# A graph-attention and product-key-memory kernel: 16 diagonals split over two engines, first choices reordered, gates between pieces of logits

### What does this kernel compute?

```python
x = x + graph_attention(layernorm(x), adj)      # 3327 rows of 128; 4 heads of 32; dense masked softmax
# product-key memory and causal attention, on layernorm(x), N = 3327, 8 heads:
scores = both halves of (x @ Wq_pk) against 128 keys each          # per row and head
s, rows = top16 of the sums of top16 + top16                       # 16 table rows per row and head
w = softmax(s)
k = sum_j w[j] * keys_table[rows[j]];  v = sum_j w[j] * values_table[rows[j]]
out = softmax(causal(q @ k.T)) @ v
x = x + out @ Wo
```

### What does the change do?

`SHARED = 4`, so the first `US = 32` units share their diagonals: ScalarE makes 8 (diagonals 0 to 7) and VectorE the other 8 in one instruction behind the weights. For these units ScalarE does its half right behind the exponentials of slot v instead of at the end, and makes all the slot's masks at the end. At the start, the weights of units 0 and 1 are made after the second and third choice instead of after all five. Where VectorE isn't collecting a pass, it makes one step's gates behind each piece of logits but the last, which concerns slots with two or three pieces (units 32 to 95).

```diff
+SHARED = 4
+    US = NH * SHARED
             def sum_rows(n):
                 if n.late:
-                    pe.wait_ge(diag_late, n.u - UA + 1)
+                    pe.wait_ge(diag_dve, n.u - UA + US + 1)
                 else:
-                    pe.wait_ge(diag_ready, n.u + 1)
+                    pe.wait_ge(diag_act, n.u + 1)
+                    if n.u < US:
+                        pe.wait_ge(diag_dve, n.u + 1)
...
-                for k in range(TOPK):
+                for k in range(TOPK // 2 if n.u < US else TOPK):
                     ins = nc.scalar.activation(diag[:, n.d, k, :], ident[:], ACT.Copy, scale=wts[:, n.ring, k:k + 1])
-                ins.then_inc(diag_ready, 1)
+                ins.then_inc(diag_act, 1)
...
-                if early_masks is not None:
+                shared = diag_for is not None and not diag_for.late and diag_for.u < US
+                if shared:
+                    diagonals(diag_for)
+                elif early_masks is not None:
                     mask_pairs(*early_masks)
...
-                if diag_for is not None and not diag_for.late:
+                if diag_for is not None and not diag_for.late and not shared:
                     diagonals(diag_for)
-                if late_masks is not None:
+                if shared and early_masks is not None:
+                    mask_pairs(early_masks[0], late_masks[1])
+                elif late_masks is not None:
                     mask_pairs(*late_masks)
...
                 for u in range(AHEAD):
                     weights(unit(u))
-                for u in range(2):
-                    diagonals(unit(u))
+                    if 1 <= u <= 2:
+                        diagonals(unit(u - 1))
...
-                if not n.late:
+                if not n.late and n.u >= US:
                     nc.vector.tensor_scalar(wts[:, b, :], wexp[:, b, :], wrec[:, b:b + 1], None, ALU.mult).then_inc(wts_ready, 1)
                     return
                 after(mark(nc.vector.tensor_scalar(wts[:, b, :], wexp[:, b, :], wrec[:, b:b + 1], None, ALU.mult)))
+                k0 = 0
+                if not n.late:
+                    dve.sem_inc(wts_ready, 1)
+                    k0 = TOPK // 2
                 if not (isinstance(n.u, int) and n.u < 2):
                     dve.wait_ge(kv_ps, n.u - 1)
-                nc.vector.tensor_tensor(diag[:, n.d, :, :], ident_ps.unsqueeze(1).to_broadcast([P, TOPK, P]),
-                                        wts[:, b, :].unsqueeze(2).to_broadcast([P, TOPK, P]), ALU.mult).then_inc(diag_late, 1)
+                nc.vector.tensor_tensor(diag[:, n.d, k0:TOPK, :], ident_ps.unsqueeze(1).to_broadcast([P, TOPK - k0, P]),
+                                        wts[:, b, k0:TOPK].unsqueeze(2).to_broadcast([P, TOPK - k0, P]), ALU.mult).then_inc(diag_dve, 1)
...
                     if c == 1 and diag_for is not None:
                         spread(diag_for)
+                    if c < first_gates:
+                        gate(steps_of(v)[c])
 
                 t, nch = n.t, chunks[n.t]
+
+                first_gates = 0
+                if v is not None and pass_before(v) is None:
+                    first_gates = min(nch - 1, len(steps_of(v)))
...
-                    for s in steps_of(v):
+                    for s in steps_of(v)[first_gates:]:
                         gate(s)
...
                 for u in range(AHEAD):
                     choose(unit(u))
-                spread(unit(0))
-                spread(unit(1))
+                    if 1 <= u <= 2:
+                        spread(unit(u - 1))
```

More of the change, by code:

```diff
@@ L417, in build @@
         wts_ready = sem("wts_ready")
-        diag_ready = sem("diag_ready")
-        diag_late = sem("diag_late")
+        diag_act = sem("diag_act")
+        diag_dve = sem("diag_dve")
         kv_ps = sem("kv_ps")
```

### What did one profiled run look like?

How to read it: one execution, slowest core, us unless ns; L and a number is a source line. 1 busy time by engine, 2 the same in 40 slices (tenths; PEclk the granted TensorE clock), 3 DMA queues, 4 the chain that set the end, 5 groups by cost and what they waited for, 6 DMA issues and landing times.

```text
span 4469.2 us, 73885 instructions
## 1 busy us (share of the span) xinstructions
PE 3898.0 (87%) x22455; PEld 3139.8 (70%) x22455; DVE 3499.1 (78%) x12682; ACT 2310.9 (52%) x6450; POOL 3154.1 (71%) x3340
## 2 busy tenths in 40 slices
PE   5476778778888888889799999999999999999999
PEld 4365666666767767667677777777777777777777
DVE  7787888888888888787687777877778777787773
ACT  4366666666767677676434334343343433434433
POOL 0476677777777767666777777777777777777774
PEclk8688888989999999999999999999999999999999
DMA  2355555555555555555433434334333343343332
GB/s 74 87 163 149 147 158 159 162 171 164 167 171 176 165 171 174 162 157 170 149 106 106 120 106 119 107 106 120 106 115 110 106 120 105 107 119 106 106 105 76
DMA packets 278315, 588.85 MB, mean 132 GB/s; under 512 B 60304, under 2 KB 161552, under 8 KB 276752
## 3 DMA queue, kind: packets, MB, share of 16 engines
q0 software_dynamic: 159744, 436.42, 33.6%
q1 hardware_dynamic: 118160, 147.55, 10.6%
HBM read 569.45 MB, written 14.29 MB: 131 GB/s over the span
## 4 chain that ended last, share of the span: by engine, by line
PE 51%; DVE 14%; POOL 14%; ACT 11%; issue 8%; DMA 1%; DVEq 0%; POOLq 0%; ACTq 0%
PE ps L747 22%; POOL big L598 14%; PE ps L784 10%; PE ps L769 9%; ACT big L959 6%; DVE big L1233 3%; PE ps L774 3%; PE ps L675 3%; PE ps L677 1%; ACT big L1021 1%; PE ps L761 1%; PE ps L734 1%; DMA big<-adj_cols 1%; ACT big L997 1%; DVE hit L1432 1%
## 5 line engine op out<-in xcount | busy, mean ns | idle before, releaser
L598 POOL DMA_INDIRECT big<-kv_table,row_no x3328 | 3152.2, 947 | 1229.2 <-issue 1029.2
L747 PE MATMUL ps<-big 128*128 128x256 f32 x6656 | 1576.5, 398 | 245.6 <-ACT big L959 162.8
L747 PEld LDWEIGHTS ps<-big 128*128 128x128 f32 x6656 | 1325.0, 201 | 487.8 <-ACT big L959 190.1
L1010 ACT ACTIVATE big<-big,nmax 128x512 f32<-128x512 f32 (+3 forms) x784 | 520.6, 665 | 614.1 <-DVE nmax L1491 613.9
L769 PE MATMUL ps<-big 128*128 128x512 f32 (+3 forms) x1568 | 729.8, 576 | 113.4 <-DVE big L1475 105.8
L1475 DVE TENSOR_SCALAR_CACHE_REDUCE big<-ps 128x512 f32<-128x512 f32 x576 | 398.1, 691 | 521.8 <-PE ps L769 510.8
L784 PE MATMUL ps<-big 128*128 128x128 f32 x5616 | 756.3, 279 | 46.9 <-ACT big L1021 37.8
L784 PEld LDWEIGHTS ps<-big 128*128 128x128 f32 x5616 | 682.0, 192 | 86.4 <-ACT big L1021 70.2
L1021 ACT COPY big<-ps 128x512 f32<-128x512 f32 (+3 forms) x784 | 413.3, 542 | 471.5 <-PE ps L774 470.9
L1233 DVE SCALAR_TENSOR_TENSOR big<-ps,neg_d,big 128x256 bf16<-128x256 f32 x1352 | 541.3, 475 | 62.2 <-ACT big L946 59.2
L769 PEld LDWEIGHTS ps<-big 128*128 128x128 f32 x1568 | 244.3, 193 | 367.4 <-DVE big L1475 357.3
(11 more groups left out here) (152 smaller groups left out, 4142.2 us busy)
## 6 DMA issues: line engine op xcount, KB each, us to landing
big<-adj_cols SPq DMA_DIRECT2D x325, 256.0 KB, 3.7
big<-kv_table,row_no POOLq DMA_INDIRECT x3328
kv_spill<-big SPq DMA_DIRECT2D x48, 256.0 KB, 4.7
big<-kv_spill SPq DMA_DIRECT2D x8, 1536.0 KB, 7.3
big<-kv_spill SPq DMA_DIRECT2D x8, 1280.0 KB, 6.9
big<-kv_spill SPq DMA_DIRECT2D x8, 1024.0 KB, 6.0
big<-kv_spill SPq DMA_DIRECT2D x8, 768.0 KB, 5.4
big<-kv_spill SPq DMA_DIRECT2D x8, 512.0 KB, 4.3
```

The lines of the kernel that those rows point to most:

```text
L598: nc.gpsimd.indirect_dma_start(rows_of(n)[:, k, :], None, kv_table[:, :], bass.IndirectOffsetOnAxis(ap=row_no[:, n.ring, k:k + 1], axis=0) ...
L747: mm = pe.matmul(ps[:, B_KV, 0:256], diag[:, n.d, k, :], rows[:, k, :], start=(k == 0), stop=(k == TOPK - 1))
L1010: nc.scalar.activation(prob[:, c * 512:c * 512 + w], prob[:, c * 512:c * 512 + w], ACT.Exp, bias=nmax[:], accum_out=rpart[:, c:c + 1]).the ...
```

### What were the times without the change?

| what | value |
|---|---|
| time of the profiled execution / span | 4471.05 us / 4469.2 us |
| busy share of the span: TensorE, VectorE, ScalarE, GpSimd | 87%, 78%, 52%, 71% |
| chain that ended last: PE, DVE, POOL, ACT | 51%, 14%, 14%, 11% |
| GpSimd's gathers waited for `sum_rows` (PE ps L747), whole run | 94.8 us, 39 times, longest 11.1 us |
| the same wait in 1100:2200 us | 50.3 us, 23 times |
| a piece's logits waited for VectorE (PE ps L769 <- DVE big L1475), 1100:2200 us | 92.2 us, 36 times |
| VectorE waited for logits (L1475 and L1482 <- PE ps L769), 1100:2200 us | 73.3 us, 50 times, and 43.0 us, 40 times |
| one gate instruction (DVE L1233, two for a step) | 475 ns by the page; 8 took 3.22 us at 612.60 us |
| first and last making of an early unit's weights (DVE L1446) | 177.2 us, 2163.7 us |

### Faster or slower?

The edit saved 0.89% of the run time.

The kernel after the change took 4445.97 us (median of 4 runs, 4442.63 to 4448.92) against 4488.1 us before (4 runs, 4478.81 to 4489.83): a ratio of 0.9911, with a 95% interval of 0.9898 to 0.9923, or 35 to 46 us less. The forecast was 4443 us. The profile of the kernel before is of an execution of 4471.05 us, 17 us under its median and faster than its four timed runs; that of the kernel after is of one of 4443.09 us.

A forecast was written before the change was run, and what follows sets the result against it. The prediction took GpSimd's gathers to bound the kernel, with 94.8 us of waits for `sum_rows` nearly all there was to win; 30 (diagonals) + 12 (gates) + 2 (start) = 44 us gave 4443 us, 8 times in 10 between 4415 and 4475.

The forecast's parts named there:

- GpSimd's gathers pace the kernel: Whole run: 16 gathers need about 20 us a unit, about 4160 us in all; only 94.8 us of waits can be won.
- ScalarE's diagonals in the first 32 units: Units 0 to 31: ScalarE's part falls from 6.2 to 3.1 us; 30 of the gathers' about 40 us lost return.
- the diagonals leave the path by moving them: Units 0 to 31: ScalarE's remaining 3.1 us leave the path from a slot's end to the next `sum_rows`; within the 30 us.
- VectorE's side: First 32 units: 1.15 us more, some 18.8 of 20 us, fits; rival: VectorE paces, about 4510 us (over 0.3% slower: 0.06).
- The start, forecast at 2 us: Kernel start: reordering gives 2 us, since the third gather waits for the first `sum_rows` only that long.
- The gates between pieces, forecast at 12 us: Units 32 to 95: 0.8 us gate pairs fill VectorE's idle time; 12 of the gathers' 50.3 us lost return.

### Why was the prediction right, and where a term of it was not?

**What sets the time.** The forecast was that GpSimd's gathers pace the kernel, 1.25 us each and 16 to a unit, and that only their waits for `sum_rows`, 94.8 us in all, can be won. (`sum_rows` is TensorE's weighted sum of a unit's gathered rows; its end frees the buffer for the unit two further on.) That held. The kernel got faster because the change cut these waits to 55.8 us, 39 us less; the median fell by 42 us (ratio 0.9911, 0.9898 to 0.9923). Of the 39 us, 18.2 us lie from 300 to 800 us, where the diagonals of the first 32 units were shared and made early (29.3 to 11.1 us), 10.7 us before 300 us, at the reordered start (11.3 to 0.6 us), and 9.1 us from 1200 to 2300 us, where gates went between the pieces of logits (50.0 to 40.9 us). And when GpSimd was given 1.24 us more to do in each of the first 32 units of the changed kernel, 39.7 us in all, the time over that of the kernel before rose from 0.9911 to 0.9982, by 32 us; 28 us were due, since 11.7 us of the delay only took the place of waits. Over the kernels tried, time and wait go together:

| kernel | gathers' wait for `sum_rows`, profiled run, us | profiled span, us | ratio to before |
|---|---|---|---|
| before | 94.8 | 4469.2 | 1 |
| all 16 diagonals made early by ScalarE, masks all at the slot's end | 102.3 | 4489.3 | 1.0010 |
| start reordered alone | 88.6 | 4462.8 | 0.9982 |
| gates between pieces alone | 84.5 | 4473.6 | 0.9985 |
| diagonals shared alone | 80.5 | 4464.8 | 0.9953 |
| whole change without the gates | 59.7 | 4445.4 | 0.9914 |
| whole change | 55.8 | 4441.3 | 0.9911 |

Span less wait is 4384 to 4389 us in the five kernels whose gathers took 950 ns, and 4374 us in the two whose gathers took 947 ns (3 ns x 3328 = 10 us), so the spans of those two, the kernel before among them, stand 10 us too low beside the others. In the kernel with GpSimd delayed (948 ns a gather) the same, less the 39.7 us, is 4466.3 - 46.4 - 39.7 = 4380 us.

TensorE's granted clock is no rival for the first 32 units: from 300 to 800 us it was 0.87 of full speed before and after, while 387 gathers went by instead of 373. From 1800 to 2100 us it was 0.95 before and 0.97 after; what part that has in the later 9 us wasn't separated.

The Trainium skill (Perfetto Trace Analysis, Identifying the Most-Contended Engine) takes the engine with the highest occupancy, and counts occupancy a fair measure for GpSimd. By that, VectorE at 78% comes ahead of GpSimd at 71% here. The measurement decides otherwise: between two gathers lie 0.30 us that don't count as busy, so a GpSimd that never rests shows 0.95 / 1.25 = 76%, and it is GpSimd's delay that reached the end.

**Main cause of the gain: ScalarE's diagonals in the first 32 units.** It was forecast that `sum_rows` waits for them, that 3.1 us instead of 6.2 us of them in another place would free it, and that 30 us would come of it. The mechanism is right. (The 6.2 and 3.1 us were too high: in the timelines 16 diagonals take 4.77 us and 8 take 2.43 us, as neighbouring ones overlap; 388 ns is the duration of one.) With the diagonals shared and nothing else changed the kernel took 4465.7 us against 4484.46 us, 19 us less; with the start reordered and ScalarE's half made early as well, 4446.83 us, 38 us less. TensorE's wait for ScalarE's diagonals up to 800 us, 121.2 us before, was gone, and 76.4 us of waiting for the gathered rows stood in its place. But the 30 us were mis-sized. They were taken from the gathers' 40.7 us of waits up to 800 us, and 11.3 us of those lie before 300 us, at the start, where sharing alone leaves 10.0 us. Of the other 29.3 us the whole change took away 18.2 us.

**That the diagonals leave the path by moving them.** Moving without sharing won nothing: with all 16 still made by ScalarE, right behind the exponentials, and the masks all at the slot's end, the kernel took 4490.24 us against 4484.46 us. Much of the wait went from the diagonals to the copy of the keys behind them on the same engine (14.1 us before, 87.3 us there), and the gathers' wait up to 800 us was 47.0 us instead of 40.7. So ScalarE's work ahead of the copy had to come down; how much of the 87.3 us is the moved masks' wasn't separated. What the early place adds once the work is halved wasn't run by itself either: the gathers' wait from 300 to 800 us is 13.7 us with the diagonals shared alone and 8.6 us with the early place and the start added, 5 us less. The medians of those two kernels are 19 us apart, of which the start's wait is 10 us and 7 us lie in waits from 1200 to 2300 us, where their code is the same; so no time can be put on the early place.

**VectorE's side.** It was forecast to reach 18.8 us of 20 us a unit, tight but enough. In 250:450 us after the change it was busy 178.29 us while 152 gathers, 9.5 units, went by: 178.29 / 9.5 = 18.8 us, and the unit took 21.1 us. The Trainium skill (SBUF — State Buffer, SBUF: two separate sides) warns that GpSimd can't write its transfers' descriptors while VectorE runs an instruction in a 2-port mode. No such stall is seen here: with VectorE at 89% instead of 81% in that stretch, a gather still starts as a rule 0.95 + 0.30 us after the one before. No run here shows in which mode VectorE's instructions ran.

**The start, forecast at 2 us: the term that was mis-sized.** It was reasoned that the third unit's gathers wait for the first `sum_rows` only that long. The two units before them are through at 181 us (the 32nd gather starts at 179.94 us), but the first `sum_rows` ran from 182.3 to 191.1 us, because its diagonals came behind all five first choices: the next gather started at 191.91 us, after 11.0 us. With the start reordered alone this wait fell to 0.3 us and the kernel took 4473.57 us against 4478.55 us (ratio 0.9982, 3 to 13 us less). The rows around 180 us would have shown it beforehand. In the gathers' waits the start was worth 10.7 us where 2 us were forecast, and the diagonals 18.2 us where 30 us were; that the two misses nearly cancelled, 28.9 us for 32 us, is luck.

**The gates between pieces, forecast at 12 us.** Alone they gave 3 to 11 us (4476.87 us against 4484.46 us). The gathers' wait from 1200 to 2300 us was 37.1 us with them alone and 40.9 us in the whole change; in the whole change with GpSimd delayed it was 40.9 us as well, and in the five kernels that have the old gates 47.0 to 53.6 us. So there is an effect on that wait, of 6 us at the least and 9 us from the middle of one group to that of the other. But the whole change without them took 0.9914 and with them 0.9911 of the time before, and whether they add more than a few us to the rest stays open: the intervals are wider than that.

### What carries over to other kernels?

Find the engine whose instructions follow each other at a fixed interval, count what that interval times their number gives, and value a change by the waits of that engine alone: here 94.8 of 4469 us, however long the others wait. Look at the start by itself, where one wait of 11 us came from preparing five units before finishing the first. And when a wait is on an engine that works in order, moving work ahead can move the wait to what then comes behind it, as here to the copy of the keys (14.1 us to 87.3 us); giving half of the work to an engine with room took it away.

### What did the runs show that I had not expected?

- Moving 4.8 us of ScalarE's work a unit off the path to `sum_rows` saved nothing and cost 0 to 9 us (4490.24 us against 4484.46 us), though ScalarE was busy only 51% of that run and 63% of 300 to 800 us.
- The same gather took 947 ns on average in some executions (the one before, the start reordered alone) and 950 ns in others with no related difference in code: 10 us over 3328 gathers, a quarter of the effect studied. Two single profiled runs would have shown 28 us of a gain of 42 us.
- GpSimd's wait for `sum_rows` from 1200 to 2300 us varied between 47.0 and 53.6 us over five kernels that are identical in that stretch.
